# The second norm's scaling moved from ScalarE to VectorE, and the first weights and text fetched and split in five parts

**Trace summary.** The page is one execution under the profiler, slowest core; times in us unless marked ns, Lnnn a source line. Parts: engine busy times, 40 slices in busy tenths (PEclk is TensorE's granted clock), DMA queues, the critical chain, the costliest instruction groups (busy, mean ns, idle before and its releaser), DMA issues.

```text
span 762.4 us, 12382 instructions
## 1 busy us (share of the span) xinstructions
PE 740.3 (97%) x4605; PEld 625.1 (82%) x4605; DVE 497.7 (65%) x837; ACT 382.4 (50%) x955; POOL 495.8 (65%) x407
## 2 busy tenths in 40 slices
PE   5999999999999998999999999999999999999998
PEld 4879787777777766889899898898898898898986
DVE  5578666779787798758646548449358367466473
ACT  4633678788787789645244333234133333334220
POOL 2854258788887676629397948947758668659500
PEclk9999999999999999999999999999999999999999
DMA  8621011011010111250012031021111111120102
GB/s 338 257 74 43 1 42 43 2 43 43 2 44 1 58 56 57 74 189 1 1 72 94 1 111 55 24 88 55 56 56 56 55 56 57 56 80 30 56 1 96
DMA packets 21434, 48.12 MB, mean 63 GB/s; under 512 B 1920, under 2 KB 3456, under 8 KB 20864
## 3 DMA queue, kind: packets, MB, share of 16 engines
q1 hardware_dynamic: 21376, 47.34, 17.6%
HBM read 43.65 MB, written 1.84 MB: 60 GB/s over the span
## 4 chain that ended last, share of the span: by engine, by line
PE 80%; DVE 10%; POOL 5%; issue 3%; ACT 2%; DMA 1%; SPq 0%; DVEq 0%; ACTq 0%; POOLq 0%
PE ps L318 24%; PE ps L319 23%; PE ps L320 23%; PE ps L635 3%; POOL prob L1846 3%; PE ps L618 2%; DVE tmp L1618 2%; DVE blk L1623 2%; PE ps L651 2%; DVE h_lo L1234 1%; DVE nmax L1418 1%; DVE u L1618 1%; DMA txt_raw<-in_ctx_txt 1%; ACT prob L993 1%; POOL ksq L1779 1%
## 5 line engine op out<-in xcount | busy, mean ns | idle before, releaser
L1846 POOL TENSOR_TENSOR prob<-prob,prec 112x1028 f32<-112x1028 f32 x64 | 91.7, 1455 | 35.6 <-DVE prec L1423 34.8
L993 ACT ACTIVATE prob<-ps,nmax 112x257 f32<-112x257 f32 (+1 forms) x256 | 103.2, 426 | 15.2 <-DVE nmax L1418 15.2
L1948 POOL TENSOR_TENSOR w_res<-w_raw,w_hi 128x512 fp32r<-128x512 f32 x56 | 89.8, 1614 | 29.6 <-ACT w_hi L852 29.0
L1634 DVE SCALAR_TENSOR_TENSOR acc<-ps,wtok,acc 128x512 f32<-128x512 f32 x56 | 41.7, 748 | 72.8 <-PE ps L320 72.7
L318 PE MATMUL ps<-ed_hi,h_hi 128*128 128x512 f32 x224 | 88.0, 393 | 1.1 <-DVE h_lo L1234 0.9
L319 PE MATMUL ps<-ed_lo,h_hi 128*128 128x512 f32 x224 | 87.3, 390 | 0.0
L320 PE MATMUL ps<-ed_hi,h_lo 128*128 128x512 f32 x224 | 87.3, 390 | 0.0
L319 PE MATMUL ps<-t_lo,w_hi 128*128 128x448 f32 x224 | 82.0, 366 | 0.0
L318 PE MATMUL ps<-t_hi,w_hi 128*128 128x448 f32 x224 | 81.9, 365 | 0.0
L1857 POOL TENSOR_TENSOR ed_lo<-ed_raw,ed_hi 128x512 fp32r<-128x512 f32 x32 | 41.2, 1317 | 53.7 <-ACT ed_hi L852 53.7
L1418 DVE TENSOR_REDUCE nmax<-ps 112x1 f32<-112x257 f32 (+1 forms) x192 | 65.2, 409 | 11.6 <-PE ps L618 11.4
(11 more groups left out here) (287 smaller groups left out, 2027.7 us busy)
## 6 DMA issues: line engine op xcount, KB each, us to landing
ed_raw<-in_wd SPq DMA_DIRECT2D x8, 1024.0 KB, 5.5
w_raw<-in_wg SPq DMA_DIRECT2D x7, 1024.0 KB, 5.5
w_raw<-in_wu SPq DMA_DIRECT2D x7, 1024.0 KB, 5.6
ctx_raw<-in_ctxT SPq DMA_DIRECT2D x8, 768.0 KB, 4.6
txt_raw<-in_ctx_txt SPq DMA_DIRECT2D x2, 944.0 KB, 6.6
X<-in_x SPq DMA_DIRECT2D x1, 1792.0 KB, 11.9
acc<-X SPq DMA_DIRECT2D x7, 256.0 KB, 4.7
out<-acc SPq DMA_DIRECT2D x7, 256.0 KB, 2.0
```

The costliest lines, as they stand in the source:

```text
L993: act.activation(prob[g][:, r, k0:k1], ps[0:S, r, k0:k1], ACT.Exp, bias=nmax[:, g, r, kind:kind + 1], accum_out=psums[:, g, r, kind:kind + ...
L1634: dve.scalar_tensor_tensor(acc[:, j, :], ps[:, down_bank(e, j), :], wtok[:, j, e:e + 1], acc[:, j, :], ALU.mult, ALU.add).then_inc(acc_don ...
L1846: pool.tensor_tensor(p, p, prec[:, g, :, kind:kind + 1].to_broadcast([S, R, k1 - k0]), ALU.mult)\
L1948: pool.tensor_tensor(results[u][i], sources[u][i], f(w_hi[u][i][:]), ALU.subtract).then_inc(w_lo_done[u], 1)
```

**Timings so far.**

| what | value |
|---|---|
| median of the timed runs | 764.49 us |
| the profiled execution's own time | 764.23 us |
| its span in the trace | 762.4 us |
| TensorE (PE) busy | 740.3 us (97%) |
| VectorE (DVE) busy | 497.7 us |
| ScalarE (ACT) busy | 382.4 us |
| GpSimd (POOL) busy | 495.8 us |
| 0 to 26.5 us: PE busy, DMA | 17.59 us, 353 GB/s |
| 275 to 290 us: PE, DVE, ACT, POOL busy | 13.20, 14.62, 12.74, 9.97 us |
| 290 to 300 us: the same | 9.17, 8.72, 9.55, 8.27 us |
| 300 to 310 us: the same | 8.81, 7.99, 9.21, 6.18 us |
| 310 to 320 us: the same | 8.94, 7.23, 6.37, 7.65 us |
| 350 to 420 us: PE busy | 69.85 us |

**Task.**

```python
# x: (8, 112, 512), context: (8, 375, 512); D = 512, 16 heads of 32
x = x + attn(layernorm(x))            # first block
x = x + xattn(layernorm(x), context)  # image keys 0:257, text keys 257:375
x = x + ffn(layernorm(x))             # 8 experts, all computed, mixed by router weights

# xattn
q     = rms_norm(linear(x, q_w), norm_q_w)
k     = rms_norm(linear(ctx_txt, k_w), norm_k_w);        v     = linear(ctx_txt, v_w)
k_img = rms_norm(linear(ctx_img, k_img_w), norm_k_img_w); v_img = linear(ctx_img, v_img_w)
out   = linear(attention(q, k_img, v_img) + attention(q, k, v), o_w)

# _layernorm(x): (x - mean) / sqrt(var + 1e-5)
```

**Modification.** Two parts. At the start, the first weights are fetched in three transfers (the first quarter of the sum for half of the columns; the other three quarters for that half; the other half of the columns) and the first text in three (first quarter, second quarter, last two quarters). Five of these transfers, two of weights and three of text, come in place of the first two of before, and the last of the weights follows them; ScalarE's and VectorE's splits follow these parts.

At the end of attention, the scaling of the second norm (x minus mean, times 1/std, 128x512) is one VectorE instruction in place of a small VectorE one and a ScalarE one. ScalarE computes the root earlier or later in the step and takes the exponentials in other groups; VectorE adds the second residual a step's end earlier; all four splits of the output weights come in one step; the dense unit goes ahead of the third turn in all steps; and GpSimd's splits of the up weights in the steps m = 6 and 7 wait until the norm of tile 5 is written. GpSimd's sums of squares of keys and one of its bias additions change places. Left out of the diff below are declarations of semaphores and of the buffer `nmr`.

```diff
@@ -69,9 +69,13 @@
 UNITS += [(f"k{c}", 1) for c in range(C)] + [("q", 0, c) for c in range(C)]
 UNITS += [("v0", 1), ("s", 1), ("qs", 0)] + [("q", 1, c) for c in range(C)] + [("v1", 1), ("v2", 1)]
 
+WK_PARTS = [(slice(0, 1), slice(0, D // 2)), (slice(1, C), slice(0, D // 2)), (slice(0, C), slice(D // 2, D))]
+TEXT_PARTS = [slice(0, 1), slice(1, 2), slice(2, C)]
+TEXT_BEHIND = ((0,), (1, 2), ())
+
 QSTEP = 8
 
-BIAS_STEPS = (2, 6, 10, 11, 14, 15, 18)
+BIAS_STEPS = (2, 6, 10, 14, 15, 18, 19)
 
 STEPS = [((u, b), (v, b)) for b in range(2, B - 1) for u, v in (("k0", "k1"), ("v0", "k2"), ("v1", "k3"), ("v2", "s"))]
 STEPS += [((u, B - 1), (v, B - 1)) for u, v in (("k0", "k1"), ("k2", "k3"), ("v0", "s"), ("v1", "v2"))]
...
@@ -359,11 +361,13 @@
 
         @block.sync
         def _(sp):
-            sp.dma_start(wk_raw[:, :, 0:H2], wkT[:, :, 0:H2]).then_inc(d_wk[0], 16)
-            sp.dma_start(txt_raw[0][:], ctx_txt[0]).then_inc(d_txt[0], 16)
-            sp.dma_start(wk_raw[:, :, H2:D], wkT[:, :, H2:D]).then_inc(d_wk[1], 16)
+
+            for j, (k, n) in enumerate(WK_PARTS):
+                sp.dma_start(wk_raw[:, k, n], wkT[:, k, n]).then_inc(d_wk[j], 16)
+                for i in TEXT_BEHIND[j]:
+                    sp.dma_start(txt_raw[0][:, TEXT_PARTS[i], :], ctx_txt[0, :, TEXT_PARTS[i], :]).then_inc(d_txt[i], 16)
             sp.dma_start(col[:], cols).then_inc(d_small, 16)
-            sp.dma_start(txt_raw[1][:], ctx_txt[1]).then_inc(d_txt[1], 16)
+            sp.dma_start(txt_raw[1][:], ctx_txt[1]).then_inc(d_txt[3], 16)
             sp.dma_start(X[:], x.rearrange("(t p) d -> p t d", p=P)).then_inc(d_x, 16)
             sp.dma_start(wki_raw[:], wkiT).then_inc(d_wki, 16)
             sp.dma_start(ctx_raw[0][:], ctxT[0]).then_inc(d_ctx[0], 16)
@@ -501,15 +505,15 @@
 
             for c in range(2):
                 begin(("kt", 0, c))
-            pe.wait_ge(wk_lo_done, 1)
             for k in range(C):
+                pe.wait_ge(wk_lo_done, min(k, 1) + 1)
                 pe.wait_ge(txt_lo_done, k + 1)
                 for c in range(2):
                     mm = mm3(pe, ps[:, bank(("kt", 0, c)), 0:TXTN], wk_hi[:, k, c * P:(c + 1) * P],
                              wk_lo[:, k, c * P:(c + 1) * P], txt_hi[0][:, k, :], txt_lo[0][:, k, :], k == 0, k == C - 1)
                     if k == C - 1:
                         mm.then_inc(fill_mm, 1)
-            pe.wait_ge(wk_lo_done, 2)
+            pe.wait_ge(wk_lo_done, 3)
             for c in range(2, C):
                 ktxt(0, c)
             ktxt(1, 0)
@@ -745,13 +749,8 @@
                 if n == N - 2:
 
                     first_product(0, 0, 0, False)
-                if n >= 4 * (B - 2) + 2:
-
-                    turn(n, 2)
-                    dense(STEPS[n][0])
-                else:
-                    dense(STEPS[n][0])
-                    turn(n, 2)
+                dense(STEPS[n][0])
+                turn(n, 2)
                 dense(STEPS[n][1])
                 if n == N - 2:
                     first_product(0, 0, 1, False)
@@ -918,15 +917,18 @@
 
             def wk_split(j):
                 act.wait_ge(d_wk[j], 16)
-                n = slice(j * H2, (j + 1) * H2)
-                hi(wk_hi[:, :, n], wk_raw[:, :, n]).then_inc(wk_hi_done, 1)
+                k, n = WK_PARTS[j]
+                hi(wk_hi[:, k, n], wk_raw[:, k, n]).then_inc(wk_hi_done, 1)
 
             wk_split(0)
             act.wait_ge(d_txt[0], 16)
-            for k in range(C):
+            hi(txt_hi[0][:, 0, :], txt_raw[0][:, 0, :]).then_inc(txt_hi_done, 1)
+            wk_split(1)
+            for k in range(1, C):
+                act.wait_ge(d_txt[min(k, 2)], 16)
                 hi(txt_hi[0][:, k, :], txt_raw[0][:, k, :]).then_inc(txt_hi_done, 1)
-            wk_split(1)
-            act.wait_ge(d_txt[1], 16)
+            wk_split(2)
+            act.wait_ge(d_txt[3], 16)
             hi(txt_hi[1][:], txt_raw[1][:]).then_inc(txt_hi_done, 1)
             act.wait_ge(d_small, 16)
             ktxt_out(0, 0)
...
@@ -1016,13 +1018,6 @@
                 act.wait_ge(ln2_var, b + 1)
                 root(lnr0[:, b:b + 1], lnx[:, b:b + 1]).then_inc(ln2_root, 1)
 
-            def x2_norm(b):
-                act.wait_ge(ln2_done, b + 1)
-                if b >= 2:
-                    act.wait_ge(fill_mm, AT["t2", b - 2] + 1)
-                act.activation(xn2[b % 2][:], X[:, b, :], ACT.Identity, bias=nmr[:, b:b + 1],
-                               scale=rstd[:, b:b + 1]).then_inc(xn2_done, 1)
-
             def xt_out(b):
                 u = ("t2", b)
                 act.wait_ge(fill_mm, AT[u] + 1)
@@ -1068,35 +1063,31 @@
                 if m >= 2:
 
                     xt_out(m - 2)
-                if m == NT - 1:
-                    x2_norm(m - 1)
                 first = STEPS[n][0] if m < 2 else None
+
+                heads = 1 if first and first[0][0] == "k" else 2
                 if n + 2 < N:
-                    exps(n + 2, 0, 1)
+                    exps(n + 2, 0, heads)
                 dense_out(first)
                 if n + 2 < N:
-                    exps(n + 2, 1, 2)
-                if n + 2 < N:
-                    exps(n + 2, 2, 3 if m >= 1 else 4)
+                    exps(n + 2, heads, 3 if m >= 1 else 4)
                 if m == 6:
                     split_e(0, 1, 2, C)
-                if 1 <= m < NT - 1:
+                if 1 <= m < NT - 2:
                     x2_root(m - 1)
-                    if n + 2 < N:
-                        exps(n + 2, 3, 4)
+                    exps(n + 2, 3, 4)
+                elif m == NT - 2:
+                    exps(n + 2, 3, 4)
+                    x2_root(m - 1)
 
                 dense_out(STEPS[n][1])
-                if 1 <= m < NT - 1:
-                    x2_norm(m - 1)
                 if g == 1 and b + 3 < B:
                     ctx_split(b + 3)
                 if n == N - 10:
-                    wo_split(0)
-                    wo_split(1)
+                    for c in range(C):
+                        wo_split(c)
                 elif n == N - 9:
                     split_o(0)
-                    wo_split(2)
-                    wo_split(3)
                 elif n == N - 7:
                     act.wait_ge(wr_zero, 2)
                     act.wait_ge(d_wr, 16)
@@ -1144,7 +1135,6 @@
 
             split_o(NT - 1)
             x2_root(NT - 1)
-            x2_norm(NT - 1)
             silus(0, 0, 0)
             silus(0, 0, 1)
             logits_out(0)
@@ -1326,14 +1316,16 @@
             dve.memset(ones[:], 1.0).then_inc(const_ones, 1)
             def wk_rest(j):
                 dve.wait_ge(wk_hi_done, j + 1)
-                n = slice(j * H2, (j + 1) * H2)
-                lo(wk_lo[:, :, n], wk_raw[:, :, n], wk_hi[:, :, n]).then_inc(wk_lo_done, 1)
+                k, n = WK_PARTS[j]
+                lo(wk_lo[:, k, n], wk_raw[:, k, n], wk_hi[:, k, n]).then_inc(wk_lo_done, 1)
 
             wk_rest(0)
             for k in range(C):
+                if k == 1:
+                    wk_rest(1)
                 dve.wait_ge(txt_hi_done, k + 1)
                 lo(txt_lo[0][:, k, :], txt_raw[0][:, k, :], txt_hi[0][:, k, :]).then_inc(txt_lo_done, 1)
-            wk_rest(1)
+            wk_rest(2)
             dve.wait_ge(txt_hi_done, C + 1)
             lo(txt_lo[1][:], txt_raw[1][:], txt_hi[1][:]).then_inc(txt_lo_done, 1)
             dve.wait_ge(d_x, 16)
@@ -1449,12 +1441,15 @@
                 ln_sums((b,))
                 dve.tensor_scalar(lnx[:, b:b + 1], mv[:, b, 1:2], LN_EPS, None, ALU.add).then_inc(ln2_var, 1)
 
-            def x2_rstd(b):
+            def x2_norm(b):
                 s = slice(b, b + 1)
                 dve.wait_ge(ln2_root, b + 1)
                 refine(rstd[:, s], lnr0[:, s], lna[:, s], lnx[:, s]).then_inc(dve_own, 1)
                 dve.wait_ge(dve_own, own.next())
-                dve.scalar_tensor_tensor(nmr[:, s], mv[:, b, 0:1], -1.0, rstd[:, s], ALU.mult, ALU.mult).then_inc(ln2_done, 1)
+
+                if b >= 2:
+                    dve.wait_ge(fill_mm, AT["t2", b - 2] + 1)
+                dve.tensor_scalar(xn2[b % 2][:], X[:, b, :], mv[:, b, 0:1], rstd[:, s], ALU.subtract, ALU.mult).then_inc(xn2_done, 1)
 
             def xt_rest(b):
                 u = ("t2", b)
@@ -1497,7 +1492,11 @@
                 m = n - 4 * (B - 2)
                 if n + 1 < N:
                     reciprocals(n + 1)
-                if 1 <= m < NT:
+                if m == 1:
+                    x2_add(0)
+                if m == NT - 1:
+
+                    x2_norm(m - 2)
                     x2_add(m - 1)
                 if n:
                     unit = STEPS[n - 1][1]
@@ -1511,12 +1510,13 @@
                 if 2 <= m < 5:
                     xt_rest(m - 2)
                 if m >= 5:
-                    if m < NT:
+                    if m == NT - 1:
                         x2_sums(m - 1)
-                    if m == NT - 1:
-                        x2_rstd(m - 1)
```

(31 more changed lines are left out.)

**Effect.** The kernel now needs 0.52% less time.

The kernel after took 760.83 us (median of 7 runs, 759.46 to 762.65), the kernel before beside it 764.76 us: ratio 0.9948, 95% interval 0.9936 to 0.9960, or 4.0 us less (3.1 to 4.9).

What follows compares the result with a forecast made beforehand. The prediction took TensorE, busy 740 of 762 us, to bound the kernel, so only its idle time could be won. 764.49 less 0.95 (start) and 2.2 (end of attention) gave 761.3 us, range 759.0 to 764.0.

Steps and rivals of the forecast that it cites:

- the move of the norm: End of attention, about 275 to 320 us: seven scalings leave ScalarE (4.9 us); 2.2 of TensorE's 4.0 us of waits go.
- Start: Kernel's start: first product 2.7 us earlier, near 5.9 us, but only 0.95 us of it kept at the first image-key product.
- The named bank: Bank ScalarE empties into KX at 33.68 to 34.32 us: comes free no earlier, so first image-key product starts about 34.4 us.
- The strongest way to the slower side: VectorE, nearly full from 275 to 290 us, becomes the limit: 3.3 us added, no waits go, 766.8 us; slower 0.08.

**Why the total was right and one of its two terms was not.**

The change made the kernel 4.0 us faster (ratio 0.9948, 0.9936 to 0.9960), where 3.2 us were forecast (761.3 us; 760.83 measured). The main cause of that gain is not the move of the norm, which the forecast gave 2.2 of its 3.2 us and which alone gave 0.0 us. It is work put in another order on ScalarE and GpSimd, in front of what TensorE waits for, which the forecast did not price (1.3, 1.1 and 1.4 us), and next to it the start (1.6 us). That the total came out close is luck. By what each part was worth when it alone was changed ("lead" is how much earlier TensorE begins the same product than in the trace of before):

- **Start, forecast 0.95 us: 1.6 us (0.9 to 2.2).** The mechanism was right in part: the first product began 3.12 us earlier (2.7 forecast), and most of it was given back. The forecast had the later parts arrive in time and put the whole loss on one bank, which ScalarE empties behind the split of the text-value weights. In the trace after, 1.63 of the 3.12 us were gone by 26 us: 0.36 us waiting for the second quarter's split, and 1.06 us in that TensorE waited 1.33 us (0.27 us before) for a copy that ScalarE did only after splitting the second text. That text came later than before, though as many bytes stand ahead of it: its split began at 12.09 to 12.44 us in four traces with the new start, and at 11.04 to 11.29 us in six with the start of before. The named bank cost 0.13 us: ScalarE copied it from 33.42 to 34.06 us, and the next user began at 34.11 us; the bank before it, freed at 30.44 us, cost as much. In two other traces of kernels with this start, the split of the image-value weights came at about 30 us instead of 27 to 28 us, a copy behind it came late, and the lead at 35 us was -0.7 and -2.0 us. The Trainium skill, in "PSUM — Partial Sum Buffer", section "Engine vs sequencer instructions", says that ScalarE's queue is strictly first in, first out; by that rule a copy that is ready sits behind a split whose data is not, and the traces agree (a split that waited until 30.05 us, the copy behind it at 31.87 us, TensorE's wait of 1.68 us until 32.56 us). With the copies put ahead of these waits the kernel took 759.38 us, the lowest median of all; its interval (0.9925 to 0.9950) overlaps that of the change itself, and the lead in its trace is the same, so a gain from it is not shown.
- **GpSimd's squares of keys and bias additions, forecast nothing: 1.3 us (0.7 to 2.0).** The forecast left this part of the diff out. The scaling of the probabilities stood behind two squares of keys (193.86 us before, 191.19 us with the new order), and TensorE waited 0.41 us for it; 0.65 us of wait for a key mean went too. In the trace the part is 0.93 us. How much is the squares' and how much the bias addition's was not taken apart.
- **ScalarE's exponentials, forecast nothing: 1.1 us (0.4 to 1.8).** Two heads instead of one go ahead of a value unit's copy in the middle steps. The forecast read the hunk as part of attention's last steps. Most of it stood in no list of waits: TensorE's 184 score products between 100 and 258 us covered 22.1 us before and 20.7 us with it, at the same 0.52 us for one, as in five steps the third product no longer waited 0.28 us for an exponential. A new idle stretch took 0.65 us of that back, and a wait of 0.49 us for GpSimd's scaling went.
- **The output weights' four splits in one step, forecast nothing of their own: 1.4 us in the traces.** Three waits of 0.21, 0.48 and 0.31 us between 268 and 276 us, 1.0 us together, are gone. This part was not run alone; it is the difference between kernels that have it and kernels that don't.
- **The norm's scaling on VectorE, forecast 2.2 us: 0.0 us (ratio 1.0001, 0.9992 to 1.0009).** This is the step that failed. ScalarE did lose 4.9 us of work, and TensorE's 3.8 us of waits for its copies did go (the forecast counted 4.0; 0.2 of them lie at 269 us, ahead of this stretch). But in their place came 3.5 us of waits before TensorE turns a normed tile (1.5 us for the scaled tile, 2.0 us for VectorE's addition of the second residual, which empties the bank) and 0.7 us in which the score products were held up, and between 276 and 320 us the kernel was 1.07 us slower. The forecast priced VectorE's new instruction right (0.55 us each time) and missed what stands in front of it, which now lies on TensorE's path: the norm's small dependent instructions and VectorE's other work. In one step two of the small ones took 1.83 and 0.91 us instead of 0.16 us, for as long as GpSimd's scaling of the probabilities ran (303.90 to 306.75 us), and TensorE then waited 1.25 us. They met GpSimd before the change as well, for the next tile (1.21 us each), where no wait of TensorE came of it. With GpSimd's scaling put behind the norm in that one step, the norm's move alone was worth 1.7 us (1.0 to 2.4), near the 2.2 us forecast. So the collision is shown to be the cause of most of what was missing. The other 2.2 us of waits (0.78, 0.23 and 1.23 us) stayed when the collision was removed. The trace puts them down to VectorE's other work, as it had no idle time ahead of them; no run tried that.

The Trainium skill, in "SBUF — State Buffer", section "SBUF: two separate sides", says that VectorE instructions with two SBUF inputs and GpSimd instructions that read SBUF contend for a shared port pair, which one of them holds for its whole instruction while the other is blocked. The trace agrees: GpSimd's scaling is two instructions, and the small ones ended with them, at 305.83 and 306.78 us against 305.82 and 306.75 us.

The strongest way to the slower side, that VectorE being full from 275 us on would cost 3.3 us, came only in part: with the norm's move alone VectorE was busy for 3.3 us more from 276 to 320 us, but the waits for ScalarE's copies went, and 1.07 us were lost. The total was right because the 2.2 us that the norm did not give were made good by parts that the forecast did not price. The parts alone sum to more than 4.0 us (1.6 + 1.3 + 1.1 + 1.4 + 0.0 = 5.4); start and GpSimd's order together gave 2.0 us (1.2 to 2.8) where their sum is 2.9. Each value is uncertain by some 0.7 us, so it stays open whether they overlap or this is the spread of the runs.

**What to carry to other kernels.**

When a diff reorders several engines, price each hunk by the stretch in which it runs; a hunk in a shared step function acts in all steps, whatever the change is called. Work moved off a busy engine wins only if the chain of small instructions in front of its new place is short and runs free of GpSimd, so look at what GpSimd does at that moment. In an engine that works in order, put what frees another engine's buffer ahead of any wait for a transfer, and compare starts over several executions, as single ones differed here by about as much as the new start was worth, or more.

**What the runs showed of the hardware that was not expected.**

- Instructions of VectorE on 128x1 elements took up to 1.83 us instead of 0.16 us beside a GpSimd instruction on 112x1028, and 0.16 us once the two were kept apart.
- The begin of the first image-key product moved by 1.4 us between six kernels whose start is that of before (34.94 to 36.33 us) and by 3.2 us between four with the new start (34.10 to 37.33 us), while from there to the expert blocks unchanged stretches agreed within some 0.15 us.
- With the start of before, most of the 1.4 us is the time at which TensorE's products grow fast. Its first products of 472 columns follow one another by 0.39 us (about 1.2 columns a nanosecond, the lower of its two levels, 1.2 and 2.4 GHz), later ones by 0.21 us. After the same idle time up to 8.6 or 8.7 us, the last pair 0.39 us apart began at 11.16 us in the quickest of the six and at 14.25 us in the slowest, though the profile's granted clock reads 1.00 throughout.
- With the first two transfers cut into five, those behind them came later, though as many bytes stand ahead of them; why was not tried. The second text's split, which waits for its transfer, began at 11.04 to 11.29 us in six traces with the start of before and at 12.09 to 12.44 us in four with the new one; that of the image-value weights at 27.15 to 27.48 us and at 27.99 to 30.05 us.
